# A decoder layer with routed experts: softmax denominators transposed around the reciprocal, masks and one tile's rows issued elsewhere, new step order

## What was changed

The denominators: VectorE transposes 32x32 blocks of heads and denominators out of PSUM, takes the reciprocal of one column of each block, and transposes the reciprocals back, repeated over 16 partitions each; the add of the two heads' denominators and the shuffle go away, and ScalarE copies only the head rows of the lower heads. The masks are issued by SyncE, each ahead of the next context. The rows of tile 4 are sent ahead of experts 5 and 6, without their wait, and expert 7's weights behind tile 5's rows. Waits on a semaphore count that the engine has already waited for are left out. The step list is another one.

```diff
@@ VectorE, pv
-link(v.scalar_tensor_tensor(row_sums[:, ks], src[:, ks, 1], hmask[:, 0:1], lower_heads[:, i % 2, ks, 0], ALU.mult, ALU.add))
-v.scalar_tensor_tensor(head_rows[:, ks], src[:, ks, 0], hmask[:, 0:1], lower_heads[:, i % 2, ks, 1], ALU.mult, ALU.add)\
+both = src[:, ks].rearrange("p k h s -> p h k s")
+if len(halves(i)) == 1:
+    both = both.to_broadcast([128, 2, 2, S])
+dve_after(lower_ready, i + 1)
+link(v.transpose(sums_T[:, :], both))
+v.scalar_tensor_tensor(head_rows[:, ks], src[:, ks, 0], hmask[:, 0:1], lower_heads[:, i % 2, ks], ALU.mult, ALU.add)\
     .then_inc(dve_read, 1)
 linked()
-link(v.stream_shuffle(head_sums[:, ks], row_sums[:, ks], SWAPPED))
+link(v.reciprocal(recips_T.rearrange("p b h -> p h b"), sums_T[:, HD:HD + 2 * (2 * S - HD)].rearrange("p (h x) -> p h x", h=2)[:, :, 0::2 * HD]))
 linked()
-link(v.reciprocal(head_sums[:, ks], head_sums[:, ks]))
+link(v.transpose(recip_rows, recips_T.unsqueeze(3).to_broadcast([128, 2 * S // (2 * HD), 2, HD])))
...
-v.tensor_tensor(OT[:, ks, i % C], head_rows[:, ks], head_sums[:, ks], ALU.mult).then_inc(heads_ready, 1)
+v.tensor_tensor(OT[:, ks, i % C], head_rows[:, ks], recip_rows[:, ks], ALU.mult).then_inc(heads_ready, 1)
@@ ScalarE
-a.activation(lower_heads[:, i % 2, ks], src[:, ks], ACT.Copy, scale=hmask[:, 1:2])
+a.activation(lower_heads[:, i % 2, ks], src[:, ks, 1], ACT.Copy, scale=hmask[:, 1:2])
-if m == C - 1:
-    act.wait_ge(*out_read("ck", i))
-    for p in range(2):
-        act.dma_start(keysT[...], mask[...]).then_inc(mask_in[u % 2], 16)
@@ SyncE
+def place_mask(u):
+    sp.wait_ge(*out_read("ck", C * u + C - 1))
+    for p in range(2):
+        sp.dma_start(keysT[...], mask[...]).then_inc(mask_in[u % 2], 16)
...
+place_mask(0)
 sp.wait_ge(*out_read("ax", 0))
...
 for u in range(2, B):
+    place_mask(u - 1)
     sp.wait_ge(out_full, 1 + max(OUT["ck", C * (u - 1) - 1], OUT["cv", KC * (u - 1) - 1]))
     sp.dma_start(context[:, u % 2], ctxT[u]).then_inc(ctx_in[u % 2], 16)
...
-        if t >= 4:
+        if t > 4:
             sp.wait_ge(t_stats, t - 3)
         sp.dma_start(xs[:, t % 4], tile_rows(t)).then_inc(tile_in[t % 4], 16)
 for t in range(EARLY, E + 1):
+    if t == 6:
+        load_expert(7)
+    load_tile(t)
     if t == 4:
         load_expert(5)
         load_expert(6)
-    if t == 5:
-        load_expert(7)
-    load_tile(t)
@@ all engines
+def first_wait(engine):
+    waited = {}
+    def after(sem, count):
+        if waited.get(sem, 0) >= count:
+            return
+        waited[sem] = count
+        engine.wait_ge(sem, count)
+    return after
@@ the step list, its end alone
-"tk al rk zf ex zb ex al f1 pv sc f1*2 zx f1 rk zb sc f2 sy rk sb zf f2 zx al zn wm sc sx zb wm*2 zn rk al*2 zf en zn f1 wm f1 zx en zb "
-"f2 ei wm room zf first zn first sc zx ei first*2 sc first*4 rk*2 zb first*4 tot first al*2 first*3 "
+"sy zb sb f2 sc sx zn zf rk f2 zx zb al f1 zn*2 sc zf zn rk f1 rk al*2 zb f2 zx room zf sc wm zx zn wm sc rk wm al zb rk wm*2 al en ei "
+"first*2 ei first*3 tot first en first*10 "
```

More of the change, by code:

```diff
@@ L106 @@
 SETUP_DVE = 14
-SWAPPED = [(n + HD) % (2 * HD) for n in range(2 * HD)]
 EARLY_PIECES = FIRST_PIECE[1 + next(q for q, blocks in enumerate(FEED) if BLOCKS - LATE - 1 in blocks)]
@@ L234, in decoder_layer @@
         negmax = take(2 * 2 * 128).rearrange("p (r k n) -> p r k n", r=2, k=2)
-        lower_heads = take(2 * 2 * 2 * S).rearrange("p (r k h s) -> p r k h s", r=2, k=2, h=2)
-        head_rows, head_sums, row_sums = [take(2 * S).rearrange("p (k s) -> p k s", k=2) for _ in range(3)]
+        lower_heads = take(2 * 2 * S).rearrange("p (r k s) -> p r k s", r=2, k=2)
+        head_rows, recip_rows = [take(2 * S).rearrange("p (k s) -> p k s", k=2) for _ in range(2)]
+        sums_T = take(2 * 2 * S)
+        recips_T = take(2 * 2 * S // (2 * HD)).rearrange("p (b h) -> p b h", h=2)
         moved_x1 = take(2 * D).rearrange("p (r d) -> p r d", r=2)
@@ L460, in move_rows @@
                     sp.dma_start(resid[at:at + hi - lo, j], moved_rows[lo:hi, u % 2]).then_inc(rows_moved[u], 16)
+            def place_mask(u):
+                sp.wait_ge(*out_read("ck", C * u + C - 1))
+                for p in range(2):
+                    sp.dma_start(keysT[HD * (1 - p) + 1:128:2 * HD, u % 2, :, p], mask[u:u + 1].unsqueeze(1).to_broadcast([HG, C, KX]))\
+                        .then_inc(mask_in[u % 2], 16)
             def load_expert(e):
@@ L511, in _ @@
                     load_expert(0)
+            place_mask(B - 1)
             move_x1(B - 1)
@@ L559, in _ @@
         def _(pe):
+            pe_after = first_wait(pe)
             mm = nc.tensor.matmul
@@ L661, in _ @@
                     if i == 0:
-                        pe.wait_ge(w_third, 16)
-                    pe.wait_ge((x_first_in, x_second_in, x_early_in, x_early_in)[i] if i < 4 else x_late_in, 16)
-                    pe.wait_ge(*out_read("aw", 0, C - 1))
+                        pe_after(w_third, 16)
+                    pe_after((x_first_in, x_second_in, x_early_in, x_early_in)[i] if i < 4 else x_late_in, 16)
+                    pe_after(*out_read("aw", 0, C - 1))
                     project_rows(slot, xT_sb[:, i], W["W3"])
                 elif stage == "aw":
-                    pe.wait_ge(w_third, 16)
-                    pe.wait_ge(consts_in, 16)
+                    pe_after(w_third, 16)
+                    pe_after(consts_in, 16)
                     for m in range(C):
@@ L677, in _ @@
                     last.then_inc(out_full, 1)
-                    pe.wait_ge(setup, 10)
+                    pe_after(setup, 10)
                     dst = out_slot(slot + C + 1)
@@ L696, in _ @@
                     dst = out_slot(slot)
-                    pe.wait_ge(*out_read("at", i))
-                    pe.wait_ge(*out_read("av", i))
+                    pe_after(*out_read("at", i))
+                    pe_after(*out_read("av", i))
                     mm(dst[0:S, 0:D], probsTA[0:S, i % 2], va[0:S, i % 2], start=True, stop=True).then_inc(out_full, 1)
@@ L702, in _ @@
                     if i == 0:
-                        pe.wait_ge(w_out if kind == "c" else w_self, 16)
-                    pe.wait_ge(heads_ready, h + 1)
+                        pe_after(w_out if kind == "c" else w_self, 16)
+                    pe_after(heads_ready, h + 1)
                     project_rows(slot, src, W[w])
@@ L714, in _ @@
                     if u == 0:
-                        pe.wait_ge(w_cross, 16)
-                    pe.wait_ge(ctx_in[u % 2], 16 * (u // 2 + 1))
+                        pe_after(w_cross, 16)
+                    pe_after(ctx_in[u % 2], 16 * (u // 2 + 1))
                     project_keys(slot, m, context[:, u % 2])
@@ L725, in _ @@
                     if i == 0:
-                        pe.wait_ge(w_query, 16)
-                    pe.wait_ge(*out_read("ax", i))
+                        pe_after(w_query, 16)
+                    pe_after(*out_read("ax", i))
                     project_T(slot, W["cq"], x1T[:, i % 4])
@@ L730, in _ @@
                     if i == 0:
-                        pe.wait_ge(w_self, 16)
-                    pe.wait_ge(*out_read("cx", i))
+                        pe_after(w_self, 16)
+                    pe_after(*out_read("cx", i))
                     for q, w in enumerate(("sq", "sk")):
@@ L743, in _ @@
                         u, g, m, p = group(i)
-                        pe.wait_ge(*out_read("cq", u))
-                        pe.wait_ge(*out_read("ck", C * u + C - 1))
-                        pe.wait_ge(mask_in[u % 2], 32 * (u // 2 + 1))
+                        pe_after(*out_read("cq", u))
+                        pe_after(*out_read("ck", C * u + C - 1))
+                        pe_after(mask_in[u % 2], 32 * (u // 2 + 1))
                         for j in range(HG):
@@ L784, in _ @@
                         blocks, kp, v = (range(KC), KP, values[0:KP, u % 2]) if kind == 0 else ((KC,), S, vrows[0:S, u % 2:u % 2 + 1])
-                        pe.wait_ge(*out_read(*(("cv", KC * u + KC - 1) if kind == 0 else ("sv", u))))
+                        pe_after(*out_read(*(("cv", KC * u + KC - 1) if kind == 0 else ("sv", u))))
                         for p in range(2):
@@ L798, in _ @@
                         if q == 0:
-                            pe.wait_ge(w_ffn, 64)
-                        pe.wait_ge(*out_read("sx", min(blocks[-1] + 1, B - 1)))
+                            pe_after(w_ffn, 64)
+                        pe_after(*out_read("sx", min(blocks[-1] + 1, B - 1)))
                     dst = out_slot(slot)
@@ L816, in _ @@
                 elif stage == "sc":
-                    pe.wait_ge(*out_read("zx", i))
+                    pe_after(*out_read("zx", i))
                     dst = out_slot(slot)
@@ L823, in _ @@
                 elif stage == "rk":
-                    pe.wait_ge(picked, i + 1)
+                    pe_after(picked, i + 1)
                     dst = out_slot(slot)
@@ L831, in _ @@
```

(78 more changed lines are left out.)

131 lines of the change are left out of this document (65 added, 66 removed), and 22 rows, old and new, of the table ORDER.

## What the kernel has to compute

```python
x = layernorm(x + attn(x))              # one head of 256
y = layernorm_g(mha(x, ctx, mask) @ co_w + co_b + x)   # 16 heads of 16, 375 keys
y = layernorm_g(mha(y, y) @ so_w + so_b + y)           # 16 heads of 16, 112 keys
y = layernorm_g(gelu(y @ fi_w + fi_b) @ fo_w + fo_b + y)
x = layernorm(x + y)
expert = argmax(x @ centroids.T)        # 8 experts, 1024 hidden
alpha  = sigmoid(x . centroids[expert])
y = x + relu((norm(x) * gamma + beta) @ W1[expert].T + b1[expert]) @ W2[expert].T + b2[expert]
out = layernorm(x + alpha * y + (1 - alpha) * x)
```

## Baseline

| | before |
|---|---|
| median of 3 runs | 421.84 us |
| profiled execution | 423.78 us |
| its span | 422.0 us |
| mean granted TensorE clock | 0.977 |
| PE busy (x instructions) | 373.7 us, 89% (x4142) |
| DVE busy | 287.2 us, 68% (x791) |
| ACT busy | 160.1 us, 38% (x339) |
| POOL busy | 119.3 us, 28% (x225) |
| chain that ended last | PE 62%, DVE 17%, DMA 7%, issue 6%, ACT 3%, POOL 3% |
| DMA | 47.77 MB, mean 113 GB/s |

### Its profile

One profiled execution on the slowest core, in us unless ns is written; L12 is line 12 of the kernel. 1 busy time (PEld: TensorE's weight loads), 2 busy tenths in 40 slices (PEclk: granted clock), 3 DMA queues, 4 the chain that ended last, 5 costly groups with the idle time before them and its releaser, 6 DMA issues.

```text
span 422.0 us, 10665 instructions
## 1 busy us (share of the span) xinstructions
PE 373.7 (89%) x4142; PEld 302.4 (72%) x4142; DVE 287.2 (68%) x791; ACT 160.1 (38%) x339; POOL 119.3 (28%) x225
## 2 busy tenths in 40 slices
PE   8989979999998798987988997988999899759992
PEld 8865657788676586665766776867889798649762
DVE  6468677887988989958868767578864575215431
ACT  1232543437154363365265262463613142222220
POOL 5322123021122052220201240322528227514322
PEclk9999999999999999999899999899999699998998
DMA  7940703002030021600000000784001309999300
GB/s 235 326 141 2 237 6 99 2 17 88 2 99 3 3 66 49 238 24 2 23 4 11 3 15 0 286 336 194 33 2 52 125 27 330 426 425 430 124 14 30
DMA packets 13445, 47.77 MB, mean 113 GB/s; under 512 B 1984, under 2 KB 7840, under 8 KB 11472
## 3 DMA queue, kind: packets, MB, share of 16 engines
q1 hardware_dynamic: 11232, 34.23, 23.4%
q0 software_dynamic: 1824, 12.35, 7.1%
q10 hardware_dynamic: 336, 0.45, 0.4%
HBM read 40.29 MB, written 4.91 MB: 107 GB/s over the span
## 4 chain that ended last, share of the span: by engine, by line
PE 62%; DVE 17%; DMA 7%; issue 6%; ACT 3%; POOL 3%; ACTq 1%; DVEq 0%; POOLq 0%
PE banks L598 9%; PE banks L771 6%; DMA arena<-x_slots 6%; PE banks L584 5%; PE banks L749 5%; DVE arena L1070 5%; PE banks L612 4%; PE banks L791 4%; PE banks L804 4%; PE banks L623 4%; DVE arena L1124 4%; PE banks L814 3%; PE banks L657 3%; PE banks L591 3%; PE banks L777 2%
## 5 line engine op out<-in xcount | busy, mean ns | idle before, releaser
L1124 DVE TENSOR_REDUCE arena<-banks 112x2 f32<-112x750 f32 (+1 forms) x128 | 77.7, 658 | 21.5 <-PE banks L755 16.3
L1408 ACT ACTIVATE arena<-banks 125x896 f32<-125x896 f32 (+2 forms) x80 | 57.5, 766 | 44.9 <-PE banks L777 35.9
L598 PE MATMUL banks<-arena 128*112 128x256 f32 (+1 forms) x224 | 60.0, 397 | 4.8 <-DVE arena L1075 4.0
L1510 POOL TENSOR_TENSOR vareps<-meanvar,scal 112x1 f32<-112x1 f32 (+1 forms) x47 | 10.2, 218 | 178.1 <-DVE meanvar L999 168.8
L598 PEld LDWEIGHTS banks<-arena 128*112 128x112 f32 (+1 forms) x224 | 38.0, 186 | 15.2 <-DVE arena L1075 6.0
L1455 ACT ACTIVATE arena<-banks,consts 128x128 f32<-128x128 f32 x64 | 18.2, 370 | 46.7 <-PE banks L612 46.7
L771 PEld LDWEIGHTS banks<-arena 32*125 32x125 f32 x768 | 24.3, 183 | 14.9 <-issue 7.0
L749 PE MATMUL banks<-arena 32*112 32x375 f32 x256 | 29.1, 520 | 6.1 <-DMA arena<-mask 1.6
L771 PE MATMUL banks<-arena 32*125 32x112 f32 x768 | 29.5, 282 | 5.5 <-ACT arena L1408 1.5
L612 PE MATMUL banks<-arena 128*128 128x128 f32 x256 | 32.8, 287 | 0.9 <-issue 0.9
L612 PEld LDWEIGHTS banks<-arena 128*128 128x128 f32 x256 | 31.6, 201 | 1.7 <-issue 1.5
(11 more groups left out here) (194 smaller groups left out, 636.5 us busy)
## 6 DMA issues: line engine op xcount, KB each, us to landing
arena<-moe SPq DMA_DIRECT2D x8, 2048.0 KB, 11.5
arena<-ctxT SPq DMA_DIRECT2D x8, 375.0 KB, 3.4
x_slots<-arena SPq DMA_DIRECT2D x8, 130.0 KB, 2.5
arena<-x_slots SPq DMA_DIRECT2D x8, 130.0 KB, 9.0
arena<-weights SPq DMA_DIRECT2D x2, 512.0 KB, 6.5
arena<-rows SPq DMA_DIRECT2D x1, 1024.0 KB, 12.0
arena<-weights SPq DMA_DIRECT2D x1, 1024.0 KB, 5.5
arena<-fi SPq DMA_DIRECT2D x2, 512.0 KB, 4.8
```

The lines of the kernel that those rows point to most:

```text
L598: last = mm(dst[0:rows, 0:D], src[:, k], w[:, k], start=k == 0, stop=k == C - 1)
L1124: last = v.tensor_reduce(negmax[0:S, n // 2 % 2, kind, at:at + 2 * HD + 1:2 * HD], half_scores(visit, half)[0:S, :, read], AX.X, ALU.max, ...
L1408: a.activation(probsT[0:used, lo:hi, n % RT, 2 * half:2 * half + 2], half_scores(visit, half)[0:used, :, lo * S:hi * S].rearrange("p j (b ...
```

## Timing with the edit

The kernel now needs 8.5% less time.

The changed kernel takes 384.85 us (median of 4 runs, 383.64 to 385.40); the kernel before, with one more run, 421.41 us. The ratio is 0.9149, with a 95% interval of 0.9094 to 0.9204: 36.6 us, or about 8.5%, faster.

What follows compares the result with a forecast made beforehand. PE was taken as the bound, VectorE close behind in attention, and late rows of tiles 4 and 5 stopping PE at the end. Sum: 421.8 - 7 (tiles) - 4 (list) - 5 (denominators and rest) = 405.8; predicted 406 us, 398 to 414.

Steps and rivals of the forecast that it cites:

- The step that failed: Attention stages: most of VectorE's saving is hidden under PE; with shorter ScalarE copies, masks moved and fewer waits, 5 us gained.
- The terms beneath it: Denominators in pv: a step with both kinds of heads falls 1.1 us, a single kind 0.2; some 15 us of VectorE.
- The tiles: Tiles at the end: sending tile 4 and 5 rows ahead of expert weights removes PE's waits; 7 us gained.
- the 8.06 us: Tiles at the end: PE's idle time ahead of tile 4 (2.92 us) and tile 5 (5.14 us).
- The list: Before the second expert layers: last two blocks finish before tiles 0 and 1's first layers, while PE waits anyway; 4 us gained.
- The way to the other side: Banks dealt anew and SyncE's waits holding back a transfer give PE new gaps in every batch: 428 us; slower by over 1%: 0.03.

## Looking back

### Why the prediction was wrong

I had forecast 406 us (398 to 414); the kernel takes 384.85 us. The direction was right, the size was not, and one step made most of the difference.

**The main cause of the measured gain: VectorE's denominator chain was on the path of the attention stages, and repeated waits held TensorE up there.** The attention stages, up to the last matmul of pv, went from 300.1 to 268.6 us, 31.5 us of the 38.3 us by which the profiled spans differ. The new denominators put alone into the kernel before took 17.1 us off them (407.75 us in all, ratio 0.9594); with the old denominators put back into the changed kernel they were 13.8 us longer (395.87 us, ratio 0.9337 instead of 0.9149). With all repeated waits issued again in the changed kernel they were 7.8 us longer (393.84 us, ratio 0.9306).

**The step that failed: "Most of it is hidden under PE; with the shorter ScalarE copies, the masks off its queue and fewer waits, I count 5 us."** The terms beneath it were right. I had put a pv step with both kinds of heads 1.1 us shorter (it costs 649 + 409 + 228 + 411 + 393 = 2090 ns after, and 449 + 442 + 402 + 1553 + 392 = 3238 ns before) and VectorE's busy time some 15 us lower (15.4 us measured with the denominators alone). What failed was the discount to a third, made because PE, busy for 89% of the span, was held to cover the rest. The chain of waits of the kernel before had the better hint: 4.5% of it, 19 us of 422, was the reciprocal's line, out of 25.5 us that it was busy in all. Three quarters of the reciprocal's time stood on the chain, because the row maxima queue behind it in VectorE's static order, and PE's next scores wait for the banks that the maxima read. Three quarters of the 15.4 us saved is 11.5 us, an estimate from these two numbers, and the measured 17.1 us is more still.

**Why PE's busy share misled.** Up to the last pv matmul PE shows 270.1 us busy and 30.0 us idle before; with the new denominators alone 265.5 us busy and 17.5 us idle, for the same 3430 matmuls. So PE had 12.5 us of idle time to give, and 4.6 us of what counted as busy went too. Much of that is the clock. Before, two gaps in which PE waits for VectorE, of 2.11 and 2.81 us, were followed by stretches at the lower of its two clock levels: the granted clock is 0.83 from 200 to 210 us, 0.75 from 260 to 265 us and 0.91 from 265 to 270 us. By these shares it lost some 3.4 us (an estimate). With the shorter chain it is 1.00 from 100 us to the last pv. The Trainium skill, "Perfetto Trace Analysis", section "Identifying the Most-Contended Engine", says that matmul busy time is not a good measure of how close a kernel is to its limit, and that the share of peak arithmetic and the weight loads' busy share are to be read in its place. This case agrees: the weight loads were busy for 72% of the span before and 78% after, so PE had more room than 89% told.

**The waits.** I named them only in passing, in the 5 us. The profiled execution has 438 separate wait instructions on PE before and 166 after, 241 and 142 on VectorE, 114 and 30 on ScalarE. With the repeated ones issued again in the changed kernel, the attention stages were 7.8 us longer: 4.5 us more idle time on PE, and 3.3 us more busy time, at a lower granted clock. The profile before gave a hint that I did not price: "issue" held 6% of the chain.

**The tiles: "I count 7 of the 8.06 us", from tile 4 sent ahead of experts 5 and 6.** The waits of 2.92 and 5.14 us did go, and the tiles fell by 10.0 us. But the cause is not the one I named, or not it alone: with the new step list alone, and the old order of rows and weights, the tiles take the same 68.0 us. The list scatters the last blocks earlier, and experts 5 and 6 are sent 7.4 us ahead of the second layers instead of 4.4 us behind their beginning. With the old list and everything else new, the tiles take 74.6 us, against 80.7 us with the old list, the old order and the new denominators alone. Waits and masks differ between these two as well, but neither changed the tiles when it was put back in the changed kernel (68.0 us). So the step that I named is seen at work there: PE waits 4.5 us for the tiles' rows and columns instead of 9.1 us. As I had warned, tile 6 takes some back: all of the 4.5 us are ahead of it. So the 7 us of the sum, for 10.0 us measured, came near for a cause that was not needed once the list was new.

**The list: "I count 4 us" between the early rows and the second layers.** This had the wrong sign. The stretch from the last pv to the second layers grew from 43.9 to 47.1 us; with the old list in the changed kernel it is 40.6 us. Doing the last blocks first costs there about what it gives in the tiles: 6.5 us against 6.6. Part of the 6.5 us is PE's clock: with the new list but the old denominators the stretch takes 44.4 us at a mean granted clock of 1.00, in the changed kernel 47.1 us at 0.93, with 0.50 from 300 to 305 us. So the list in the changed kernel is worth nothing measurable (ratio 0.9130 with the old list, 0.9149 with the new one), though alone it gave 3%.

**The masks.** I had counted on them for a part of the 5 us. With the masks issued by ScalarE again, the changed kernel takes 388.35 us, a ratio to the kernel before of 0.9130 instead of 0.9149: nothing measurable.

**The way to the other side** that I had named, new gaps from the banks dealt anew or from SyncE's waits, does not show: with the new list alone the attention stages got 4.7 us shorter, not longer, and with the masks back on ScalarE the changed kernel's are 1.0 us longer, so SyncE's waits hold up nothing that counts.

What stays open: taken out of the changed kernel one at a time, the denominators (13.8 us), the waits (7.8), the list (1.7) and the masks (1.0) account for 24.3 of the 31.5 us of attention time; the rest shows only when several are missing together. Alone, the denominators gave 17.1 us; with the old list, waits and masks together gave 12.7 us, and the waits with the new list 7.8. Whether the 4.9 us between the last two are masks or waits in the old list was not run. Nor was the new order of rows and weights alone, nor the waits of one engine alone.

### What to carry to other kernels

Where engines run static lists and hand work to each other, ask the chain of waits, not the busy share, how much of an operation is hidden. Here three quarters of the reciprocal's time stood on the chain; that share of the 15.4 us saved is 11.5 us, nearer to the 17.1 us measured than the 5 us that PE's 89% busy suggested, and still too low, as the gaps that went had also cost clock. Count the waits that an engine issues for something it has already waited for: they cost time even when they are met. When several parts of a change touch the same slack, put each in alone and take each out: the step list gave 3% alone and nothing in company.

### What the runs showed of the hardware

- A gap on PE was paid for twice in places. In the kernel before, PE's timeline (start, duration, instruction, idle before) shows it around one wait for VectorE's row maxima:

```profile
255.90 3.63 PE L814 MATMUL banks<-arena 128*128 128x256 f32 x16
262.35 0.64 PE L777 MATMUL banks<-arena 32*112 32x112 f32 x8 [2.81 <-DVE arena L1124]
262.92 3.44 PE L598 MATMUL banks<-arena 128*112 128x256 f32 x8
266.20 3.62 PE L804 MATMUL banks<-arena 128*128 128x256 f32 x16
```

  Behind the gap, 8 matmuls of 256 columns take 3.44 us, where 16 take 3.63 us ahead of it: PE had fallen from 2.4 to 1.2 GHz (the granted clock is 0.75 from 260 to 265 us), and was back a few microseconds later. Some 1.6 us (3.44 less half of 3.63) of what is shown as busy was the slower clock.

- A wait that is already met is not free. A separate wait instruction takes at least 51 ns in PE's row of the trace, 21 ns in VectorE's and 17 ns in ScalarE's, and these are also the medians. 272 more of them on PE (with 100 on VectorE and 84 on ScalarE) made the attention stages 7.8 us longer. If all of it is PE's, that is 29 ns each, so some of the 51 ns was hidden; this is an estimate from these numbers.
- VectorE's reciprocal in float32 takes about 6.25 ns for each column from 112 to 224 columns (853 and 1553 ns), against 402 and 392 ns for a shuffle and a multiply of 224 columns. Down to 14 columns it takes 228 ns. A transpose in 32x32 blocks costs 649 ns for 448 columns out of PSUM and 411 ns for 224 columns in SBUF, close to plain operations of the same size (621 ns for an add of 448 columns before, 392 ns for a multiply of 224).
